# Weighting gathered rows: one VectorE multiply per group of eight in place of eight on ScalarE

## What was changed

ScalarE's block of the weighted passes is gone. VectorE, once a group's eight gathers have landed, multiplies all its rows (128 x 2048) by the eight weights, each broadcast over 256 columns, in one `tensor_tensor`, and waits for that instruction before the first fold instead of for ScalarE ahead of every fold.

```diff
-            if fold == "weighted":
-                @block.scalar
-                def _(act):
-                    for i in range(rounds):
-                        for h in range(RING):
-                            act.wait_ge(gathered[h], (i + 1) * (16 * GROUP))
-                            for u in range(GROUP):
-                                row = rows[h][:, u * D:(u + 1) * D]
-                                nc.scalar.activation(row, row, ACT.Copy, scale=order.weight[:, (RING * i + h) * GROUP + u:(RING * i + h) * GROUP + u + 1]
-                                                     ).then_inc(weighed, 1)
...
                 def fold_group(i, h, more=True, mix=False):
                     g = RING * i + h
                     dve.wait_ge(gathered[h], (i + 1) * (16 * GROUP))
+                    if fold == "weighted":
+                        nc.vector.tensor_tensor(out=bulk(rows[h][:, 0:GROUP * D], GROUP), in0=bulk(rows[h][:, 0:GROUP * D], GROUP),
+                                                in1=order.weight[:, g * GROUP:(g + 1) * GROUP].unsqueeze(2).broadcast_to([P, GROUP, D]),
+                                                op=ALU.mult).then_inc(weighed, 1)
                     if i > 0:
                         dve.wait_ge(stored[h], i * 16)
+                    if fold == "weighted":
+                        dve.wait_ge(weighed, g + 1)
                     for u in range(GROUP):
                         before = state[h][:, (u - 1) * D:u * D] if u else state[h - 1][:, (GROUP - 1) * D:]
-                        if fold == "weighted":
-                            dve.wait_ge(weighed, g * GROUP + u + 1)
                         dve.wait_ge(chain, g * GROUP + u + 1)
```

## The program it belongs to

```python
msg = H[src, et] * ea[:, None]                       # H: one 256-wide row per node and edge type
summ = jax.ops.segment_sum(msg, dst, num_segments=n) # edges are sorted by dst on the chip first
cnt = jax.ops.segment_sum(jnp.ones_like(ea), dst, num_segments=n)
return summ / cnt[:, None] + x @ root + bias
```

## Baseline

| | before |
|---|---|
| median of 3 runs | 6268.25 us (6268.08 to 6273.88) |
| profiled execution, its own time / span | 6269.0 us / 6267.3 us |
| PE busy | 2832.0 us (45%) |
| DVE (VectorE) busy | 3675.4 us (59%) |
| ACT (ScalarE) busy | 1718.1 us (27%) |
| POOL (GpSimd) busy | 3277.8 us (52%) |
| ScalarE's weighting, L807, 832 instructions | first at 2967.8 us, last at 4459.5 us |

### Its profile

The page is one execution under the profiler, slowest core; times in us unless marked ns, Lnnn a source line. Parts: engine busy times, 40 slices in busy tenths (PEclk is TensorE's granted clock), DMA queues, the critical chain, the costliest instruction groups (busy, mean ns, idle before and its releaser), DMA issues. The chain is left out here.

```text
span 6267.3 us, 50579 instructions
## 1 busy us (share of the span) xinstructions
PE 2832.0 (45%) x12855; PEld 1655.6 (26%) x12907; DVE 3675.4 (59%) x8221; ACT 1718.1 (27%) x4386; POOL 3277.8 (52%) x3188
## 2 busy tenths in 40 slices
PE   4344000554457666797000599000220017877758
PEld 3312000322143333443000244000110004666635
DVE  8995655487757776444664432443654346777763
ACT  2262000132227663211333221233310002333322
POOL 0002777477747776001777300777457774666640
PEclk9787555755678777898555799555555558988879
DMA  0002555355535555233666533556345554999930
GB/s 9 1 1 98 187 198 192 126 200 202 202 131 182 185 187 182 100 153 133 208 210 211 186 133 142 184 206 211 130 155 203 208 177 165 333 327 327 309 88 21
DMA packets 379867, 1066.01 MB, mean 170 GB/s; under 512 B 74258, under 2 KB 162612, under 8 KB 333012
## 3 DMA queue, kind: packets, MB, share of 16 engines
q1 hardware_dynamic: 213586, 595.68, 25.0%
q0 software_dynamic: 164688, 466.32, 24.5%
q10 hardware_dynamic: 1330, 0.99, 0.0%
HBM read 541.40 MB, written 521.29 MB: 170 GB/s over the span
## 5 line engine op out<-in xcount | busy, mean ns | idle before, releaser
L790 POOL DMA_INDIRECT out_of<-table,index x936 | 985.7, 1053 | 419.8 <-issue 277.3
L790 POOL DMA_INDIRECT rows<-table,index x728 | 742.0, 1019 | 305.3 <-issue 217.5
L790 POOL DMA_INDIRECT rows<-typed_table,index x520 | 511.2, 983 | 534.7 <-DVE index L813 376.7
L790 POOL DMA_INDIRECT y<-typed_table,index x312 | 321.4, 1030 | 536.4 <-DVE index L813 441.7
L825 DVE SCALAR_TENSOR_TENSOR y<-y,by_source_anew,out_of 128x256 f32<-128x256 f32 x897 | 437.4, 488 | 262.6 <-DMA out_of<-table,index 233.2
L3082 POOL DMA_INDIRECT qv<-qv_table,index x416 | 451.2, 1085 | 219.5 <-issue 121.1
L1460 PE MATMUL bank<-x,marks 128*128 128x416 f16 x1664 | 389.1, 405 | 188.9 <-DVE marks L1520 188.9
L1473 ACT ACTIVATE marks<-hot_block,x 128x128 f16<-128x128 f16 x1248 | 369.6, 386 | 220.6 <-DVE hot_block L1031 220.6
L2126 PE MATMUL bank<-weights,turned_y 128*128 128x512 f32 x800 | 356.0, 594 | 5.5 <-ACT turned_y L2186 5.5
L1933 PE MATMUL bank<-weights,out_of 128*128 128x512 f32 x800 | 349.9, 595 | 14.5 <-DVE weights L1978 14.5
L807 ACT ACTIVATE rows<-rows,by_target_weight 128x256 f32<-128x256 f32 x520 | 214.4, 494 | 472.3 <-DMA rows<-typed_table,index 472.3
(11 more groups left out here) (586 smaller groups left out, 7210.0 us busy)
## 6 DMA issues: line engine op xcount, KB each, us to landing
states<-y SPq DMA_DIRECT2D x156, 1024.0 KB, 4.6
typed_table<-staged SPq DMA_DIRECT2D x400, 256.0 KB, 2.0
states<-state SPq DMA_DIRECT2D x78, 1024.0 KB, 4.5
states<-out_of SPq DMA_DIRECT2D x78, 1024.0 KB, 4.3
wide_states<-y SPq DMA_DIRECT2D x52, 1088.0 KB, 6.7
near<-k_rows SPq DMA_DIRECT2D x416, 128.0 KB
out_of<-table,index POOLq DMA_INDIRECT x936, 3.0
rows<-table,index POOLq DMA_INDIRECT x728, 2.9
```

The source lines that it names most:

```text
L790: pool.indirect_dma_start(out=rows[h][:, u * D:(u + 1) * D], out_offset=None, in_=table, in_offset=bass.IndirectOffsetOnAxis(ap=index[h][: ...
```

## Timing with the edit

Run time went up by 2.9%.

The changed kernel takes 6451.19 us (6438.75 to 6455.81, 8 runs) against 6266.66 us before (6261.35 to 6274.2, 8 runs). It is 184.5 us slower; the ratio is 1.0292, with a 95% interval of 1.0281 to 1.0303.

What follows compares the result with a forecast made beforehand. GpSimd's gathers were taken to bound the weighted passes. To the kernel before (6266.66 us) the prediction added 161 us for held gathers and 3 us at the pass ends, giving 6432 us, range 6398 to 6466.

Steps and rivals of the forecast that it cites:

- What bounds the passes: Weighted passes: GpSimd's gathers set the pace, 10.0 us per group of eight; ScalarE's multiplies (3.30 us) lie in their shadow.
- The hold: Weighted passes: a gather starting under the 2.2 us product is held and ends 0.82 us behind the product's end.
- The strongest counter-case: Weighted passes: a 2.2 us product holds no gather, only pass ends cost 3 us; 6271 us, chance of same 0.04.
- The loss per group: Steady group: the next gather starts 0.49 us into the product, ends at 3.02 instead of 1.44 us; 1.58 us lost.
- The folds: Weighted passes: VectorE's folds, scalar_tensor_tensor of 128x256, leave the gathers at 0.95 us.
- The pass ends: End of each weighted pass: last folds begin a full product after arrival instead of 0.71 us; 2 x 1.6 = 3 us.
- The sum: Both weighted passes: 102 x 1.58 = 161 us in held gathers plus 3 us at pass ends; 6432 us predicted.
- two-input product: VectorE in the weighted passes: such a product holds back any gather that starts under it, whatever its length.
- moving work off ScalarE is harmless in itself: Weighted passes: the change frees ScalarE, idle two thirds of the time already; no loss was assigned to this.

## Afterwards

### Why the prediction was right, and which of its steps were off

**The main cause.** The loss of 184.5 us (6266.66 to 6451.19 us) comes from GpSimd's gathers, which set the pace of both weighted passes at ten microseconds per group of eight and are held back while VectorE runs its 2.29 us product of two arrays in SBUF. The 832 gathers of these passes took 832.6 us before and 1010.5 us after. With one input of the product in PSUM, and nothing else of it changed, they took 844.2 us and the kernel 6280.77 us against 6273.44 us.

**What bounds the passes: right.** The prediction said that GpSimd's gathers set the pace and that ScalarE's 3.30 us per group lay in their shadow. GpSimd's idle time between the gathers of a pass did not change (126.4 us in each pass, before and after), and 344 us less of ScalarE's work gave nothing back.

**The hold: right.** The prediction took the hold from a 128x6400 product at the start of another pass, under which one gather lasted 6.81 us, and carried it over to 128x2048: a gather that starts under the product ends 0.82 us behind it. In the changed kernel the gather that started at 4305.61 us, under a product that ended at 4307.48, ended at 4308.30 us, 0.82 us behind. So did all 102 gathers that were held under products, to 0.01 us. The strongest counter-case, that a product of 2.2 us is too short to hold anything, did not come true: even one of 1.23 us held gathers (an idle product of 128x1024 added to the kernel before, 6354.51 us).

**The loss per group: a little under-sized.** It was put at 1.58 us and is 177.9 / 102 = 1.74 us. Of this, 1.67 us is the hold under the product. The product takes 2.29 us, not the 2.2 us assumed, and that is the whole difference of 0.09 us: a held gather starts on average 0.49 us into the product, as forecast from a single group. That group was typical of the kernel before, whose mean is 0.50 us; single groups of the changed kernel lie anywhere from 0.06 to 1.27 us. The other 0.07 us is a second gather, held under a fold.

**The folds: wrong.** The prediction had them leave gathers at 0.95 us, and so gave them no term. They hold gathers too. In the kernel before, 61 gathers that started under a fold took up to 1.21 us and ended 0.81 to 0.82 us behind it; in the changed kernel 104 of the 111 gathers that the folds stretched ended 0.81 to 0.84 us behind theirs. The gathers lose 9.7 us to folds before and 16.9 us after. With all rows weighted beforehand the folds no longer wait for ScalarE one by one and run closer together (eight in about 4.15 us instead of 4.61 us). That this is why more gathers are stretched is a reading of the timelines; no run took it away.

**The pass ends: over-sized.** Forecast were 1.6 us each; from arrival of the data to the copy of the last state the second pass went from 5.35 to 6.55 us, 1.2 us, since the closer folds give a part back.

**The sum.** 178 us in the gathers and 2.4 us at the pass ends stand where 161 and 3 us were forecast. This makes 16 of the 19 us by which the forecast, 6432 us, lies below the measured 6451.19 us; the rest was not traced.

**What marks the instructions that hold: not seen.** The prediction spoke of a "two-input product" and set it against the folds, which are scalar_tensor_tensor and which it took to leave gathers alone. It was right to name two inputs, but the operation has no part in it: the product as scalar_tensor_tensor with a scalar of 1.0 took 6452.65 us, the same. Two things count. One is where the inputs lie: both in SBUF hold a gather, one in SBUF and one in PSUM do not. The other is, in most groups, the length of the single instruction: with the product cut into eight of 128x256 VectorE worked 2.82 us per group at it instead of 2.29 us, and the kernel took 6316.05 us. In nine of the 104 groups of that kernel, though, one gather was held for 3.04 or 3.70 us, through all the short products that followed its start, and why is open.

**That moving work off ScalarE is harmless in itself** was implied and holds: with ScalarE's weighting kept and a product of the same shape added on an array that nothing uses, the kernel took 6466.56 us; with the weighting on VectorE and its weights in PSUM it took 6280.77 us.

The Trainium skill's page "SBUF — State Buffer", section "Who interferes with whom", states that a VectorE instruction with two SBUF inputs contends with a GpSimd instruction that reads SBUF, because its second input comes through a read interface that the two engines share, and that an instruction with at most one SBUF input outside the two-port modes does not contend. The runs agree: 6451.19 us with both inputs in SBUF, 6280.77 us with one of them in PSUM. The section "SBUF: two separate sides" of the same page of the Trainium skill states that whichever of two such instructions starts first gets the shared interfaces for its whole length, and that the other blocks fully. The traces agree with that: the held gathers end 0.82 us behind the product in the 1.23 us and in the 2.29 us case alike. Whether it is the gather's reading of its indices, kept in SBUF, that waits there was not tried.

### What to carry to other kernels

Where GpSimd's gathers set the pace, VectorE's idle time is not free: look in the trace for a gather that lasts longer than its neighbours and at the VectorE instruction it started under. A VectorE instruction on two SBUF arrays can cost such a kernel up to about its own length when a gather starts under it (1.7 us of 2.29 here); fusing eight short ones into one long one makes it worse (6451.19 against 6316.05 us). Keep such work on ScalarE (6266.66 us) or one of its inputs in PSUM (6280.77 us). Cutting it into short instructions helps most of the way (6316.05 us), but short ones in a train can still hold a gather for 3 us or more.

### What was not expected of the hardware

Who comes first counts to within hundredths of a microsecond. In the first weighted pass of the changed kernel there are both cases within a few groups:

```profile
3104.44 2.29 DVE L808 TENSOR_TENSOR rows<-rows,by_target_weight 128x2048 f32<-128x2048 f32 x1 [2.81 <-DMA rows<-typed_table,index]
3104.60 2.96 POOL L790 DMA_INDIRECT y<-typed_table,index  x1 [0.30 <-issue]
...
3116.74 2.34 DVE L808 TENSOR_TENSOR y<-y,by_target_weight 128x2048 f32<-128x2048 f32 x1 [5.69 <-DMA y<-typed_table,index]
3116.76 0.94 POOL L790 DMA_INDIRECT y<-typed_table,index  x1 [0.30 <-issue]
3118.01 1.90 POOL L790 DMA_INDIRECT y<-typed_table,index  x1 [0.30 <-issue]
```

A gather that started 0.16 us behind the product was held and took 2.96 us. One that started only 0.02 us behind it ran in 0.94 us, the product grew from 2.29 to 2.34 us, and the next gather, 1.27 us into it, was held for 1.90 us. The first costs 2.0 us and the second 0.95 us, so the phase in which the data arrive is worth a factor of two. Over the profiles of all kernels with one product per group and both inputs in SBUF, the latest gather that was not held started 0.04 us behind the product, and the earliest that was held 0.05 us behind it.

A VectorE product takes the same 2.29 us whether its second input is in SBUF or in PSUM (mean 2292 and 2286 ns), so moving that input cost the instruction nothing here.
